# Edge attributes in two fp16 parts turned on TensorE, and one source tile's one-hots made by ScalarE

### What does this kernel compute?

```python
def _egnn_conv(x, src, dst, edge_attr, W_msg, W_edge, W_root, b):
    msg = x[src] @ W_msg + edge_attr @ W_edge
    agg = jax.ops.segment_max(msg, dst, num_segments=x.shape[0])
    agg = jnp.where(jnp.isneginf(agg), 0.0, agg)
    return agg + x @ W_root + b
c1 = jax.nn.leaky_relu(_egnn_conv(X, src, dst, edge_attr, W1_msg, W1_edge, W1_root, b1))
c2 = jax.nn.leaky_relu(_egnn_conv(c1, src, dst, edge_attr, W2_msg, W2_edge, W2_root, b2))
```

### Which lines change?

Attributes are scaled by a power of two (from a bound summed up while the adjacency is built) and cut in two fp16 parts. A unit's 1,024 rows hold, for 128 columns, first part, rest, first part, rest; TensorE turns them in eight blocks through PSUM, ScalarE evicts them into the buffer that the matmul reads, and stores them turned for the second edge convolution, which reads them with a plain DMA. With weights laid out to match, one matmul of 128 rows replaces two of 96. In the second edge convolution ScalarE makes the fourth tile's one-hots in two passes, |line - number| and relu(1 - that). The cut of the node features goes in four pieces in place of two, and the first product tile waits for each piece as it comes to it. In the adjacency build, three of eight pairs of windows make their source one-hots in two operations.

```diff
+SPLIT_PAIRS = (1, 4, 6)
...
-        emats = sb("emats", [3 * DE, 2, D])
-        edge_w = sb("edge_w", [3 * DE, PARTS, D], F16)
+        emats = sb("emats", [P, 2, D])
+        edge_w = sb("edge_w", [P, 2, D], F16)
+        edge_scales = sb("edge_scales", [P, 2])
...
+        CUTS = [(0, 6), (6, 16), (16, 32), (32, NT)]
...
-            def load_unit(v, m):
-
-                sp.dma_start_transpose(attr_t[:, m, :].unsqueeze(1), perm_d[bass.ds(v * UNIT, UNIT), :]
-                                       ).then_inc(c_unit[m], 16)
+            def load_unit(v, m, i):
+
+                if i == 1:
+                    sp.dma_start(attr_t[:, m, :], attr_d[bass.ds(v, 1), :, :].rearrange("a q e -> q (a e)")
+                                 ).then_inc(c_unit[m], 16)
...
+                        if r == 0 and t in first_tiles:
+                            pe.wait_ge(s_rest, len(CUTS) * k + first_tiles.index(t) + 1)
...
-                    for part in range(PARTS):
-                        nc.tensor.matmul(bank[0:D, :], edge_w[:, part, :], attr_t[0:3 * DE, m, cols],
-                                         start=(part == 0), stop=False)
+                    nc.tensor.matmul(bank[0:D, :], edge_w[:, 0, :], attr_t[:, m, cols], start=True, stop=False)
...
+                        if i == 1 and h == 0 and t == len(tiles) - 1:
+                            pe.wait_ge(c_fourth, u * 2 + 2)
...
+                def turn_attr(v, v0, m):
+                    split = split_by[phase_of(v0)][0]
+                    pe.wait_ge(c_copied, v + 1)
+                    if v0 >= 2:
+                        pe.wait_ge(c_attr, v - 1)
+                    for r in range(8):
+                        last = nc.tensor.transpose(attr_banks[v0 % 2][:, r, :], split[:, m, r, :], ident_h)
+                    last.then_inc(c_turned, 1)
...
+                        if i == 0 and h == 0:
+                            turn_attr(u + 4, u0 + 4, m)
...
-                for t0, t1 in NODE_HALVES:
+                for t0, t1 in CUTS:
...
+                        if j == WPT // 2:
+                            act.wait_ge(e_at[buf], turn * 16 + 16)
+                            nc.scalar.activation(attr_chunk[buf], attr_chunk[buf], ACT.Abs,
+                                                 accum_out=attr_sums[:, bass.ds(d, 1)]).then_inc(e_summed, 1)
...
-                    nc.scalar.copy(split[:, m, :, 0:DE], raw[:, 1:9, 0:DE].bitcast(F32)).then_inc(c_top, 1)
-
-                def second_part(v, v0, m):
+                    nc.scalar.activation(split[:, m, :, :].rearrange("p r (a c) -> p r a c", a=2)[:, :, :, 0:DE],
+                                         raw[:, 1:9, 0:DE].bitcast(F32).unsqueeze(2).to_broadcast([P, 8, 2, DE]),
+                                         ACT.Copy, scale=edge_scales[:, 0:1]).then_inc(c_top, 1)
+
+                def copy_rest(v, v0, m):
                     split = split_by[phase_of(v0)][0]
-                    act.wait_ge(c_r1, v + 1)
-                    nc.scalar.copy(split[:, m, :, DE:2 * DE], cut_rest[:, m % 2, :, :]).then_inc(c_mid, 1)
-
-                def store_split(v, v0, m):
-                    split, line_parts = split_by[phase_of(v0)][0:2]
                     act.wait_ge(c_split, v + 1)
-                    act.wait_ge(c_own, v + 1)
-                    act.dma_start(perm_d[bass.ds(v * UNIT, UNIT), :].rearrange("(p r) c -> p (r c)", p=P),
-                                  split[:, m, :, :].rearrange("p r c -> p (r c)")).then_inc(c_put[m], 16)
...
+                def keep_turned(v, v0, m, kept):
+                    act.wait_ge(c_turned, v + 1)
+                    if v0 >= UR:
+                        act.wait_ge(c_fwd, v * 2 - 6)
+                        act.wait_ge(c_kept[m], kept)
+                    nc.scalar.copy(attr_t[:, m, :].rearrange("q (p r) -> q p r", r=8), attr_banks[v0 % 2].rearrange("q r p -> q p r")
+                                   ).then_inc(c_attr, 1)
+                    act.wait_ge(c_attr, v + 1)
+                    act.dma_start(attr_d[bass.ds(v, 1), :, :].rearrange("a q e -> q (a e)"), attr_t[:, m, :]
+                                  ).then_inc(c_kept[m], 16)
...
+                def fourth_one_hots(v, v0, m, landed):
+                    fourth = hot[:, m % 2, CT - 1, :]
+                    act.wait_ge(c_unit[m], landed)
+                    act.wait_ge(c_fwd, v * 2 + (slots - 2) if v0 >= 2 else slots)
+                    nc.scalar.activation(fourth, lines[:, m, 1, :].bitcast(F16), ACT.Abs, bias=minus_fourth[:, 0:1]
+                                         ).then_inc(c_fourth, 1)
+                    act.wait_ge(c_fourth, v * 2 + 1)
+                    nc.scalar.activation(fourth, fourth, ACT.Relu, bias=ones[:, 0:1], scale=-1.0
+                                         ).then_inc(c_fourth, 1)
+
+                if i == 1:
+                    for v in range(2):
+                        fourth_one_hots(v, v, v, unit_count(1, 0))
...
+                    if i == 1:
+                        fourth_one_hots(u + 2, u0 + 2, (m + 2) % UR, unit_count(1, k_ + (m + 2) // UR))
...
-                        second_part(u + 6, u0 + 6, (m + 6) % UR)
+                        keep_turned(u + 4, u0 + 4, m, k_ * 16 + 16)
...
+                        if i == 0 and h == 0:
+                            copy_rest(u + 5, u0 + 5, (m + 5) % UR)
+                            store_lines(u + 5, u0 + 5, (m + 5) % UR)
...
+                        if j // PAIR in SPLIT_PAIRS:
+                            places = place_h16[:, buf, j * READ:(j + 1) * READ].unsqueeze(1)
+                            at = j % PAIR * READ
+                            V_.tensor_tensor(hot_src[:, j // PAIR % 4, :, at:at + READ], place_rep[:, :, 0:READ],
+                                             places.to_broadcast([P, P, READ]), ALU.is_equal)
+                        elif j % PAIR == 0:
...
+                link(V_.tensor_copy(edge_w[:, 1, :], whole))
+                link(V_.tensor_copy(edge_w[0:2 * DE, 0, :], whole[0:2 * DE, :]))
+                link(V_.tensor_tensor(edge_w[2 * DE:P, 0, :], whole[2 * DE:P, :], edge_w[2 * DE:P, 1, :], ALU.subtract))
...
-                def first_rest(v, v0, m):
-                    split, raw = split_by[phase_of(v0)][0], raw_by[phase_of(v0)][m]
-                    dve.wait_ge(c_top, v + 1)
-                    V_.tensor_tensor(cut_rest[:, m % 2, :, :], raw[:, 1:9, 0:DE].bitcast(F32),
-                                     split[:, m, :, 0:DE], ALU.subtract).then_inc(c_r1, 1)
-
-                def third_part(v, v0, m):
+                def rest_and_lines(v, v0, m):
                     split, line_parts, own_src, own_flag = split_by[phase_of(v0)]
                     raw = raw_by[phase_of(v0)][m]
+                    dve.wait_ge(c_top, v + 1)
+                    if v0 > 0:
+                        dve.wait_ge(c_split, v)
                     V_.tensor_tensor(own_flag, raw[:, 1:9, DE + 1], raw[:, 0:8, DE + 1], ALU.is_equal)
                     V_.tensor_scalar(own_src, raw[:, 1:9, DE], SPAN - 1, None, ALU.bitwise_and
                                      ).then_inc(c_own, 1)
-                    dve.wait_ge(c_mid, v + 1)
-                    V_.tensor_tensor(split[:, m, :, 2 * DE:3 * DE], cut_rest[:, m % 2, :, :],
-                                     split[:, m, :, DE:2 * DE], ALU.subtract)
+                    V_.scalar_tensor_tensor(split[:, m, :, DE:2 * DE], raw[:, 1:9, 0:DE].bitcast(F32),
+                                            edge_scales[:, 0:1], split[:, m, :, 0:DE], ALU.mult, ALU.subtract)
...
-                    tiles = range(len(class_tiles(nxt_g % CLS)))
+                    tiles = range(min(len(class_tiles(nxt_g % CLS)), CT - i))
```

More of the change, by code:

```diff
@@ L65 @@
 LEAST_EXPONENT_CONV = 100
-PARAM_LOADS = 18 + 10 + 3 * 2 + 1
+PARAM_LOADS = 18 + 10 + 4 * 2 + 1
 CT = 4
@@ L91 @@
 FULL = LONG // 2
+PER_SLOT = (UNITS + 3) // 4
+assert (UNITS + 3) % 4 == 0
 MERGED = [g for g in range(GROUPS) if g % CLS > 0]
@@ L98 @@
 FILL = SLACK // P
+ATTR_CHUNK = EP * DE // (NT * P)
+assert ATTR_CHUNK * NT * P == EP * DE
 UR = 4
@@ L239, in gnn_program @@
         part_tiles = sb("part_tiles", [P, CT])
+        minus_fourth = sb("minus_fourth", [P, 1])
         base_c = sb("base_c", [CLS, 2])
@@ L257, in gnn_program @@
         peak = sb("peak", [P, 1])
-        edge_peak = sb("edge_peak", [3 * DE, 1])
+        edge_peak = sb("edge_peak", [P, 1])
+        attr_bound = sb("attr_bound", [P, 1])
         top = sb("top", [1, 1])
@@ L355, in words @@
             return t[:, :, :].rearrange("p t d -> p (t d)")[:, start:start + n]
+        attr_chunk = [words(U, b * ATTR_CHUNK, ATTR_CHUNK) for b in range(2)]
+        attr_sums = words(U, 2 * ATTR_CHUNK, NT)
+        attr_chunks_d = a["edge_attr_halves"].rearrange("h f e -> (h f e)").rearrange("(t p m) -> t p m", t=NT, p=P)
         half_cols = COLS // 2
@@ L390, in split_buffers @@
         def split_buffers(flat):
```

(110 more changed lines are left out.)

54 lines of the change are left out of this document (22 added, 32 removed).

### Where does the old version spend its time?

The page is one execution under the profiler, slowest core; times in us unless marked ns, Lnnn a source line. Parts: engine busy times, 40 slices in busy tenths (PEclk is TensorE's granted clock), DMA queues, the critical chain, the costliest instruction groups (busy, mean ns, idle before and its releaser), DMA issues. The chain is left out here.

```text
span 8243.3 us, 107306 instructions
## 1 busy us (share of the span) xinstructions
PE 4411.8 (54%) x30285; PEld 2973.9 (36%) x30285; DVE 3769.3 (46%) x9043; ACT 1155.5 (14%) x2456; POOL 2880.4 (35%) x2989
## 2 busy tenths in 40 slices
PE   6101001101048859966985666566665667666665
PEld 1000000000024439966985333333333434433433
DVE  5100000000059982545555556565566455555555
ACT  0000000000025530002112111111111211111111
POOL 1767777777730000000000332343333233333333
PEclk7555555555579979988997888788887788878887
DMA  3111111111123329864873877677777356555555
GB/s 94 35 32 32 32 24 35 32 32 32 27 70 107 112 79 365 345 272 164 351 290 131 196 196 204 182 206 195 189 202 203 96 159 167 167 151 160 159 159 149
DMA packets 1053516, 1202.47 MB, mean 146 GB/s; under 512 B 743652, under 2 KB 905060, under 8 KB 1015273
## 3 DMA queue, kind: packets, MB, share of 16 engines
q1 hardware_dynamic: 732508, 771.60, 30.6%
q10 hardware_dynamic: 224532, 309.74, 10.7%
q0 software_dynamic: 96256, 118.68, 6.6%
HBM read 746.66 MB, written 341.75 MB: 132 GB/s over the span
## 5 line engine op out<-in xcount | busy, mean ns | idle before, releaser
L817 POOL DMA_INDIRECT sorted_edges_scratch<-staging,picks x1568 | 1535.6, 979 | 615.9 <-issue 488.2
L1582 DVE TENSOR_SCALAR region<-region 128x392 f16<-128x392 f16 x2352 | 592.0, 318 | 1480.5 <-remote 1339.7
L1133 PE MATMUL psF<-region 128*96 128x512 f16 x3288 | 868.8, 409 | 572.1 <-DVE region L1934 420.0
L1035 PE MATMUL psF<-region 128*128 128x192 f16 x12005 | 1001.7, 247 | 41.0 <-DVE region L1842 41.0
L1035 PEld LDWEIGHTS psF<-region 128*128 128x128 f16 x12005 | 999.3, 98 | 42.7 <-issue 41.4
L887 POOL DMA_INDIRECT V<-group_scan_scratch,ends_u x600 | 603.0, 1005 | 1136.1 <-DMA group_scan_scratch<-region 925.7
L887 POOL DMA_INDIRECT H<-group_scan_scratch,ends_u x600 | 595.8, 993 | 1141.8 <-DMA group_scan_scratch<-region 891.3
L887 POOL DMA_INDIRECT Z<-group_scan_scratch,ends_u x100 | 97.5, 975 | 2292.6 <-DMA group_scan_scratch<-region 2174.4
L974 PE MATMUL psF<-region 128*128 128x392 f16 x1176 | 320.2, 386 | 1020.4 <-issue 613.8
L1945 DVE TENSOR_TENSOR_SCAN yT<-region,yT,psF 96x512 f32<-96x512 bf16 x420 | 534.6, 1273 | 672.0 <-issue 419.6
L1133 PEld LDWEIGHTS psF<-region 128*96 128x96 f16 x3288 | 423.6, 132 | 962.7 <-DVE region L1934 473.9
(11 more groups left out here) (327 smaller groups left out, 4728.6 us busy)
## 6 DMA issues: line engine op xcount, KB each, us to landing
region<-adjacency_scratch SPq DMA_DIRECT2D x245, 1568.0 KB, 8.3
region<-sorted_lines_scratch SPq DMA_DIRECT2D x424, 512.0 KB
group_scan_scratch<-region ACTq DMA_DIRECT2D x836, 192.0 KB
adjacency_scratch<-region ACTq DMA_DIRECT2D x49, 1568.0 KB
sorted_attr_scratch<-staging ACTq DMA_DIRECT2D x110, 256.0 KB
staging<-in_edge_rows POOLq DMA_DIRECT2D x56, 476.0 KB
sorted_attr_scratch<-Z ACTq DMA_DIRECT2D x104, 256.0 KB
sorted_edges_scratch<-staging,picks POOLq DMA_INDIRECT x1568
```

Source lines behind the costliest of these rows:

```text
L817: nc.gpsimd.indirect_dma_start(raw_d[ph], bass.IndirectOffsetOnAxis(ap=picks[:, b, r:r + 1], axis=0), staging[:, b, r, :], None).then_inc( ...
L1035: last = nc.tensor.matmul(psF[r % 2][:, 0:PARTS * D], adj[:, r, t, :], parts[:, t, :, :].rearrange("p s d -> p (s d)"), start=(t == 0), st ...
L1133: last = nc.tensor.matmul(bank[0:D, :], parts[:, tile, part, :], hot[:, m % 2, t, cols], start=False, stop=(t == len(tiles) - 1 and part = ...
L1582: last = V_.tensor_scalar(hot_key[:, j % 4, c, :], place_h, own_key[:, buf, e:e + 1], None, ALU.is_equal)
```

### How long did it take before?

| what | value |
|---|---|
| time, median of 3 | 8236.45 us (8223.39 to 8266.62) |
| profiled execution | 8245.12 us, span 8243.3 us |
| PE busy | 4411.8 us (54%) |
| PE weight loads busy | 2973.9 us (36%) |
| VectorE busy | 3769.3 us (46%) |
| ScalarE busy | 1155.5 us (14%) |
| GpSimd busy | 2880.4 us (35%) |
| DMA read, written | 746.66 MB, 341.75 MB |

### What happened to the run time?

The edit cost 6.7% of the run time.

The changed kernel takes 8799.74 us (median of 8 runs, 8785.4 to 8818.42), the kernel before 8244.33 us (8 runs). The ratio is 1.0674, 95% interval 1.0657 to 1.0691: 555 us slower.

What follows compares the result with a forecast made beforehand. It took TensorE to bound the last edge convolution's flow, with VectorE then level. Sum: 8236 - 85 (last convolution) - 20 (first) - 25 (products) + 10 (build), about 8115 us, range 7960 to 8215.

Steps and rivals of the forecast that it cites:

- The first edge convolution: First edge convolution: TensorE about even, VectorE and DMA lose work, ScalarE comes near 5 us a unit; 20 us off.
- The way to the other side: First edge convolution: ScalarE, in order with waits, limits at over 6 us a unit, costing 200 us; slower by over 0.5%: 0.08.
- The last edge convolution: Last edge convolution, bound by TensorE: one fp16 matmul for two removes 0.43 us a unit over 209 units; 85 us taken.
- the stops during the gathers: Last edge convolution: engines stand while GpSimd issues gathers; not the transposes' bandwidth, so these stops were left as they are.
- The five products: Dense products start after six tiles are cut, not after two halves plus VectorE's passes: 5 us each, 25 us.
- The adjacency build: Building the adjacency gets split one-hots and a sum of attributes: 10 us more.

Runs made afterwards that it cites:

- the five experiments: Changed kernel with turning later (8116.19), copy sooner (8387.47), copy before one DMA issue (8539.31); turning later plus whole pairs (8113.16) or short sum (8120.98 us).

### Why was the prediction wrong?

It forecast 8115 us, faster, and the kernel became 555 us slower (8799.74 for 8244.33). Point by point:

- **The first edge convolution, forecast 20 us faster, became 585 us slower (1979.4 to 2564.7, with the dense layers after it). This is the step that failed, and the main cause.** The prediction compared what each engine does in a unit (TensorE about as before, VectorE less, ScalarE near 5 us), took 20 us off, and put the wait at the hand-over between TensorE and ScalarE at nothing. It did not follow the two orders against each other. TensorE's turning of unit u+4 stands right behind its turning of a scanned block; ScalarE's copy that it waits for stands right behind the eviction of that same block. So each unit holds a round trip that nothing covers: a wait of 2.8 us in a unit that takes 8.0 us at full clock and 9.7 at a granted clock of 0.82. With the turning moved one slot later alone, 2.3 us of matmuls cover the trip, the unit takes 5.3 us, and the kernel 8116.19 us, 1.0% less than before, with ScalarE's busy time in the stage nearly unchanged (664.95 and 668.63 us). The move gave back 653 us of the stage: 478 of TensorE's idle time, and 175 of its busy time, as nearly the same matmuls ran at a granted clock of 0.81 in place of 0.78. TensorE's own work was judged rightly: 1232.84 us busy before, 1232.44 with the turning moved.
- **The way to the other side was named, ScalarE in its order as the limit with 8300 us, but as a side case.** Its size was off by more than half: a full unit took 8.0 to 9.7 us and not a little over 6, and the stage lost 585, not 200 us. And the reason in it was half right. The order of ScalarE matters: with the copy put ahead of one DMA issue alone, so that it starts about 0.7 us sooner behind the eviction, 221 us of the stage came back (one run). But ScalarE is not the limit by its work, 2.99 us busy in such a unit; the length of the round trip is.
- **The last edge convolution, forecast 85 us faster, became 58.5 faster.** The mechanism was right: a slot takes 2.28 us in place of 2.50 (next rows), and TensorE's busy time fell by 99 us (1155.84 to 1056.68). VectorE and ScalarE hold the pace; ScalarE's passes take 1.15 us where the estimate was 1. But TensorE's idle time in the stage grew by 41 us (623.6 to 664.2). That is one profile: in the five experiments, which leave this convolution as it is, it took 1687.0 to 1697.9 us, 81 to 92 less than the 1779.4 before. The kernel before has no stage lengths from those chips, where it ran 0.6% faster as a whole (about 11 us of this stage), so the forecast was near. The timeline of the changed kernel's flow:

```profile
7303.53 0.38 PE L1175 MATMUL psF<-region,edge_w 128*96 128x512 f16 x1
7303.75 1.89 PE L1183 MATMUL psF<-region 128*96 128x512 f16 x8
...
7305.05 1.15 ACT L1409 ACTIVATE region<-region,minus_fourth 128x1024 f16<-128x1024 f16 x1 [0.84 <-ACT region L1432]
...
7305.81 0.38 PE L1175 MATMUL psF<-region,edge_w 128*96 128x512 f16 x1
```

- **That the stops during the gathers are not made by the transposing DMA** held: the changed kernel has no transposing DMA, the DMA share in the last edge convolution is down from 0.57 to 0.50, and VectorE's idle stretches of 5 us and more there come to 627 us in 49 places, where they were 616 in 49.
- **The five products, forecast 25 us faster,** were 20.4 us faster, by the stage's length.
- **The adjacency build, forecast 10 us slower,** was 53 us slower. A tile takes 16.34 us for 15.07. The prediction gave its 10 us no working, and it had no late keys in it. VectorE's split operations bring the tile to 15.9 us; the rest are waits for keys. With ScalarE's pass cut to a sixteenth the tile takes 15.89 us and the keys are never late; with the split undone instead it takes 15.0 us for six tiles and then mostly about 17, 16.31 on average. Why the keys land late stays open.

The two smaller gains and the build come to -26 us; with 20 us for the first edge convolution the forecast would have been near 8200 us. That the kernel with the turning moved took 8116.19 us, nearly the 8115 forecast, is luck: its first edge convolution was 68 us faster and not 20, its build 49 us slower and not 10, and it ran where the kernel before took 8198.1 us.

The Trainium skill says in "PSUM — Partial Sum Buffer", section "Engine vs sequencer instructions", that the queues of ScalarE, VectorE and GpSimd are strictly first in, first out. This case's trace agrees: ScalarE's copy of the rest has its input ready (VectorE was done with it at 5766.49 us) and still starts only after the eviction that TensorE had to feed (5770.95, then 5771.84 us). The Trainium skill gives in "ScalarE: Activation LUTs", section "What ACT_TABLE_LOAD costs", a pass with a bias per partition as about 280 ns + 0.833 ns an element, which makes an estimate of 1,133 ns for 1,024; the trace has 1.15 us.

### What carries over to other kernels?

When a piece of work is handed from engine A to B and back, write the two orders side by side and look for a wait whose release stands behind another wait for the same engine: the sums of busy time don't show it. Put the consumer of the hand-over one stage of independent work later (here 2.3 us of matmuls) rather than making the pieces faster. In a profile the signs were: no engine near full (55%, 44% and 26%), a DMA share that fell from 0.72 to 0.45, and one pair of lines that waits once in nearly each round. Count such a wait for more than its length: here 478 us of TensorE's idle time came with 175 us more for the same matmuls, at a lower granted clock.

### What did the runs show that was not expected?

- Swapping a 0.4 us copy with a neighbouring wait and DMA issue on ScalarE changed a stage of 209 units by 221 us (one run). About half, 108 us, is idle time of TensorE; the other 113 us are the same matmuls of TensorE in less time, at a granted clock of 0.81 in place of 0.78.
- Of the units under 12 us in the first edge convolution, 35 of 168 ran at full clock in the changed kernel, 98 of 173 with the copy ahead of one DMA issue, and 145 of 180 with the turning one slot later.
- DMA moved little less in bytes (1202.47 to 1172.43 MB), but the packets fell from 1,053,516 to 643,317 with the transposing DMA gone, and the busy share of the DMA engines in the last edge convolution from 0.57 to 0.50. No run shows what time comes from it.
- In the build, the time that VectorE saved by whole pairs came back in part as waits for keys (39.6 us over 28 waits, where it was 14.2 over 21): the tile took 16.31 us for 16.38.
